# Layer norms of two passes of a fused graph network, one tile at a time or six tiles together

## What was changed

The norm of pass 6 and of pass 8 is done with `norm_six`: `finish` only adds the residual, in place in `xs`, and the mean, the centring, the squares (on ScalarE, into `hs`), the variance, the root, the scaling, and in pass 6 the second scaling and the split into three parts are each one instruction for six tiles, one step per tile, starting one tile after the six. The table of pass 6 and the output are stored six tiles at a time; the last two sixes (six tiles and two tiles) are worked off after the last tile. `root`, `variance` and `normalize` are gone.

```diff
-        return -(-tiles // (2 if p < LN_PASS else SIX if p == LN_PASS else 1))
+        return -(-tiles // (2 if p < LN_PASS else SIX if p in SIX_PASSES else 1))
...
-        return G_TILES * (NT // G_TILES - 1) if p == LN_PASS else NT - 4
+        return G_TILES * (NT // G_TILES - 1) if p in SIX_PASSES else NT - 4
...
-        def store_six(six):
-            sp.wait_ge(lo_part_made, lo_before(LN_PASS) + six.done())
+        def store_six(p, six):
+            sp.wait_ge(lo_part_made, lo_before(p) + six.done())
             sp.sem_inc(sp_ran, 1)
-            sp.dma_start(rows_of(LN_PASS + 1)[:, six.at(), :], six_stage(six)
+            if p != P_SAGE:
+                sp.dma_start(rows_of(p + 1)[:, six.at(), :], six_stage(six)).then_inc(stored[six.n % 3], 16)
+                return
+            lo, hi = six.n * SIX, min(six.n * SIX + SIX, NT - 1)
+            sp.dma_start(out[lo * P:hi * P, :].rearrange("(d p) f -> p d f", p=P), xs[:, lo:hi, :]
                          ).then_inc(stored[six.n % 3], 16)
...
-            if p == P_SAGE:
-                to = out[at.jj * P:N, :] if at.last() else out[ds(at.d() * P, P), :]
-                sp.dma_start(to, out_rows[0:LAST if at.last() else P, at.kept(), :]).then_inc(stored[at.kept()], 16)
-                return
...
-        def root(at):
-            if at.p in (P_GIN2B, P_SAGE):
-                act.wait_ge(var_made, at.i * 6 + vars_before(at.p) + at.jj + 1)
-                a_(std[:, 0:1], moments[:, 1:2], ACT.Sqrt, bias=epsilon[:, :]).then_inc(std_made, 1)
...
             if prev is not None:
-                (root if normed else high)(prev)
-            if at.p == LN_PASS and six_of(at)[0] is not None:
-                norm_six(*six_of(at))
+                high(prev)
+            if at.p in SIX_PASSES and six_of(at)[0] is not None:
+                norm_six(at.p, *six_of(at))
...
-        def variance():
-            dve.drain()
-            v.bn_stats(stats[:, :], y[:, :])
-            dve.drain()
-            v.bn_aggr(moments[:, :], stats[:, :]).then_inc(var_made, 1)
-
-        def normalize(at):
...
             elif n == 2:
-                dve.wait_ge(ch_squared, six.done())
+                dve.wait_ge(ch_squared, six.done() + centred_before(p))
                 v.reduce_sum(roots, rest, axis=AX.X).then_inc(var_made, 1)
             elif n == 3:
-                dve.wait_ge(std_made, six.done())
+                dve.wait_ge(std_made, six.done() + vars_before(p))
                 v.reciprocal(roots, std[:, six.at()])
                 dve.drain()
-                v.tensor_tensor(mine, mine, per_node(roots), ALU.mult).then_inc(row_made, 1)
+                last = v.tensor_tensor(mine, mine, per_node(roots), ALU.mult)
+                if p == P_GIN2B:
+                    dve.drain()
+                    last = v.tensor_tensor(rest, mine, per_node(rsqrt_n[:, six.at()]), ALU.mult)
+                last.then_inc(lo_part_made if p == P_SAGE else row_made, 1)
             elif n == 4:
-                dve.wait_ge(hi_made, six.done() + lo_before(LN_PASS))
-                v.tensor_tensor(rest, mine, kept[:, :, 0:H], ALU.subtract).then_inc(rest_made, 1)
+                dve.wait_ge(hi_made, six.done() + lo_before(p))
+                v.tensor_tensor(rest, mine if p == LN_PASS else rest, kept[:, :, 0:H], ALU.subtract
+                                ).then_inc(rest_made, 1)
...
-        late_parts.update({P_GIN2B: (normalize, rest_of, low_of)})
-        late_parts.update({LN_PASS: (nothing, nothing, nothing), P_GIN2A: (nothing, nothing, nothing), P_GCN: (nothing, nothing, nothing),
-                           P_SAGE: (normalize, nothing, nothing)})
+        late_parts.update({p: (nothing, nothing, nothing) for p in (LN_PASS, P_GIN2A, P_GIN2B, P_GCN, P_SAGE)})
...
             elif p == P_GIN2B:
                 dve.wait_ge(mlp_done, at.i * 6 + NT + at.jj + 1)
-                v.tensor_tensor(y[:, :], mlp[:, :], tile(xs, at), ALU.add)
-                variance()
+                v.tensor_tensor(tile(xs, at), mlp[:, :], tile(xs, at), ALU.add)
             elif p == P_SAGE:
                 dve.drain()
                 dve.wait_ge(gate_summed, turns(at))
-                v.tensor_tensor(y[:, :], ps_gate[:, 0:H], tile(xs, at), ALU.add)
-                variance()
+                v.tensor_tensor(tile(xs, at), ps_gate[:, 0:H], tile(xs, at), ALU.add)
...
-            if p == LN_PASS:
+            if p in SIX_PASSES:
                 for n in range(1, SIX + 1):
                     if n < SIX:
-                        norm_six(Six(SIXES - 2), n)
-                    norm_six(Six(SIXES - 1), n - 1)
+                        norm_six(p, Six(SIXES - 2), n)
+                    norm_six(p, Six(SIXES - 1), n - 1)
```

More of the change, by code:

```diff
@@ L288, in build @@
     cand, delta, hidT = cand_pair[:, 0:H], delta_pair[:, 0:H], gate[:, 0:P]
-    y, o, mlp = cand_pair[:, H:2 * H], cand_t[:, H:2 * H], delta_pair[:, H:2 * H]
+    o, mlp = cand_t[:, H:2 * H], delta_pair[:, H:2 * H]
     row = sb("row", [P, HID], fp32)
@@ L294, in build @@
     stage = sb("stage", [P, 3, 2, 3 * H], bf16)
-    out_rows = stage[:, :, 0, 0:2 * H].bitcast(fp32)
     stage_six = stage[:, :, :, :].rearrange("p a b f -> p (a b) f")
@@ L304, in build @@
               .rearrange("p (d f) -> p d f", f=H) for a in range(2)]
-    stats = sb("stats", [P, nc.vector.BN_STATS_DIM], fp32)
-    moments = sb("moments", [P, 2], fp32)
     std = sb("std", [P, NT], fp32)
     span_f = std[0:1, :]
-    rstd = sb("rstd", [P, 1], fp32)
     mean_all = sb("mean_all", [P, H], fp32)
@@ L484, in build @@
     LN_PASS = 3
+    SIX_PASSES = LN_PASS, P_GIN2B, P_SAGE
     def units_of(p, tiles=NT):
-        return -(-tiles // (2 if p < LN_PASS else SIX if p == LN_PASS else 1))
+        return -(-tiles // (2 if p < LN_PASS else SIX if p in SIX_PASSES else 1))
     def units_before(p, passes):
@@ L500, in vars_before, with sixes_before, centred_before @@
         return units_before(p, (LN_PASS, P_GIN2B, P_SAGE))
+    def sixes_before(p):
+        return SIXES * len([q for q in SIX_PASSES if q < p])
+    def centred_before(p):
+        return sixes_before(p) + (NCH if p == P_SAGE else 0)
     def pairs_done(at):
@@ L881, in load_msgs @@
                          .rearrange("(k u) (i f) -> (u i) k f", k=K, f=RUN_F)).then_inc(rows_back[at.two(more)], 16)
-        def store_six(six):
-            sp.wait_ge(lo_part_made, lo_before(LN_PASS) + six.done())
+        def store_six(p, six):
+            sp.wait_ge(lo_part_made, lo_before(p) + six.done())
             sp.sem_inc(sp_ran, 1)
-            sp.dma_start(rows_of(LN_PASS + 1)[:, six.at(), :], six_stage(six)
+            if p != P_SAGE:
[3 more added lines that the diff above has]
+            sp.dma_start(out[lo * P:hi * P, :].rearrange("(d p) f -> p d f", p=P), xs[:, lo:hi, :]
                          ).then_inc(stored[six.n % 3], 16)
+            if six.n == SIXES - 1:
+                sp.dma_start(out[(NT - 1) * P:N, :], xs[0:LAST, NT - 1, :]).then_inc(stored[six.n % 3], 16)
         def store_rows(at):
@@ L892, in store_rows @@
                 return
-            if p == LN_PASS:
+            if p in SIX_PASSES:
                 if at.jj >= NT - 3:
                     if at.jj != NT - 2:
-                        store_six(Six(SIXES - 1 if at.last() else SIXES - 2))
+                        store_six(p, Six(SIXES - 1 if at.last() else SIXES - 2))
                 elif at.jj > SIX and at.jj % SIX == 4:
-                    store_six(Six(at.jj // SIX - 1))
+                    store_six(p, Six(at.jj // SIX - 1))
                 return
@@ L1009, in _ @@
         for x3 in range(3):
-            sp.wait_ge(stored[x3], stored_before(NPASS, x3))
+            sp.wait_ge(stored[x3], stored_before(NPASS, x3) + (16 if x3 == (SIXES - 1) % 3 else 0))
     @block.gpsimd
@@ L1695, in high @@
             p = at.p
-            if p not in stores_of or p in (LN_PASS, P_SAGE) or waits_for_pair(at):
+            if p not in stores_of or p in SIX_PASSES or waits_for_pair(at):
                 return
@@ L1714, in middle, with norm_six @@
             a_(to[:, :, H:2 * H], frm, ACT.Copy).then_inc(mid_made, 1)
-        def norm_six(six, n):
+        def norm_six(p, six, n):
             if n == 1:
-                act.wait_ge(ch_centred, six.done())
+                act.wait_ge(ch_centred, centred_before(p) + six.done())
                 a_(hs[:, six.at(), :], xs[:, six.at(), :], ACT.Square).then_inc(ch_squared, 1)
             elif n == 2:
-                act.wait_ge(var_made, six.done())
+                act.wait_ge(var_made, vars_before(p) + six.done())
                 a_(std[:, six.at()], ln_rstd[:, six.at()], ACT.Sqrt, bias=epsilon[:, :], scale=1.0 / H
                    ).then_inc(std_made, 1)
-            elif n == 3:
-                act.wait_ge(row_made, six.done() + rows_before(LN_PASS))
+            elif n == 3 and p != P_SAGE:
+                act.wait_ge(row_made, six.done() + rows_before(p))
```

(52 more changed lines are left out.)

## The computation

```python
def _layernorm(x, axis=-1, eps=1e-05):
    m = jnp.mean(x, axis=axis, keepdims=True)
    v = jnp.var(x, axis=axis, keepdims=True)
    return (x - m) / jnp.sqrt(v + eps)

# L0: four gated steps, messages by edge type, summed by destination
x = _layernorm(x + _L0_gnn_ref(x, ..., src, dst, edge_type_4), axis=-1)
# L1: two convolutions (x + sum of neighbours, 64 -> 128 -> 128, then 128 -> 128 -> 64), relu after each
x = _layernorm(x + _L1_gnn_ref(x, edge_index, ...), axis=-1)
# L2: normalized sum of neighbours, relu, batch norm
x = _layernorm(x + _L2_gnn_ref(x, ..., edge_index), axis=-1)
# L3: feat @ W_self.T + b_self + (weighted mean of neighbours) @ W_neigh.T + b_neigh
x = _layernorm(x + _L3_gnn_ref(x, edge_weight, ..., src, dst), axis=-1)
return x
```

## Baseline

| | |
|---|---|
| median of three runs | 7859.46 us |
| the profiled execution's own time | 7843.65 us |
| its span in the profile | 7841.7 us |
| busy in the whole span | TensorE 6201.8 us (79%), VectorE 6593.8 us (84%), ScalarE 3459.2 us (44%), GpSimd 4713.4 us (60%) |
| pass 5, 5250 to 5650 us (400 us) | TensorE 276.2, VectorE 331.7, ScalarE 84.4 us busy; granted clock 0.87; DMA 0.86 |
| pass 6, 5800 to 6300 us (500 us) | TensorE 408.8, VectorE 462.2, ScalarE 200.2 us busy; granted clock 0.99; DMA 0.80 |
| pass 8, 7200 to 7700 us (500 us) | TensorE 414.8, VectorE 448.9, ScalarE 310.4 us busy; granted clock 0.93; DMA 0.75 |
| chain that ended last | VectorE 40%, TensorE 27%, DMA 13% of the span |

### One profiled run, no edit

One profiled execution on the slowest core, in us unless ns is written; L12 is line 12 of the kernel. 1 busy time (PEld: TensorE's weight loads), 2 busy tenths in 40 slices (PEclk: granted clock), 3 DMA queues, 4 the chain that ended last, 5 costly groups with the idle time before them and its releaser, 6 DMA issues.

```text
span 7841.7 us, 319419 instructions
## 1 busy us (share of the span) xinstructions
PE 6201.8 (79%) x131955; PEld 5450.9 (70%) x131956; DVE 6593.8 (84%) x14185; ACT 3459.2 (44%) x9794; POOL 4713.4 (60%) x4207
## 2 busy tenths in 40 slices
PE   3777777769988888888888878866678877756887
PEld 2444554568888887888788867766667777746777
DVE  8999999958887887888788878878889988886988
ACT  1555555544444444444455534422233432225665
POOL 2455454546665665766677666767755557655554
PEclk7899899989999999999999999988899999878998
DMA  3211121167788888888888888888888788847776
GB/s 98 87 56 62 61 65 62 55 185 210 212 218 226 218 220 227 227 221 220 231 214 217 226 250 261 265 265 266 266 243 230 227 247 258 242 138 208 210 210 176
DMA packets 940895, 1525.15 MB, mean 194 GB/s; under 512 B 339640, under 2 KB 568921, under 8 KB 936588
## 3 DMA queue, kind: packets, MB, share of 16 engines
q1 hardware_dynamic: 699820, 875.20, 38.3%
q10 hardware_dynamic: 126656, 456.61, 17.4%
q0 software_dynamic: 113056, 174.29, 12.0%
HBM read 966.21 MB, written 539.36 MB: 192 GB/s over the span
## 4 chain that ended last, share of the span: by engine, by line
DVE 40%; PE 27%; DMA 13%; DVEq 9%; issue 7%; ACT 3%; SPq 1%; POOL 0%; ACTq 0%; POOLq 0%
PE ps_agg L1329 8%; DVE work L2215 8%; DMA work<-bounce_f 7%; DVE work L2209 5%; PE ps_pair L1312 5%; DMA bounce_f<-work 4%; DVE work L2178 4%; PE ps_agg L1229 4%; DVE work L1996 4%; DVEq L2213 3%; DVE work L1988 3%; PE ps_agg L1351 2%; DVE work L2192 2%; PE ps_gate L1387 2%; DVE work L2198 1%
## 5 line engine op out<-in xcount | busy, mean ns | idle before, releaser
L1120 POOL DMA_INDIRECT work<-node_rows,work x3528 | 3896.7, 1105 | 2114.9 <-issue 1246.7
L1329 PE MATMUL ps_agg<-work 128*128 128x64 bf16 (+1 forms) x40866 | 1512.3, 197 | 531.8 <-DVE work L2215 476.7
L1312 PE MATMUL ps_pair<-rows_now,work 128*128 128x64 bf16 x44064 | 1686.6, 197 | 267.7 <-DMA work<-src_onehots 141.4
L1329 PEld LDWEIGHTS ps_agg<-work 128*128 128x128 bf16 (+1 forms) x40866 | 1419.4, 100 | 600.1 <-issue 596.0
L1312 PEld LDWEIGHTS ps_pair<-rows_now,work 128*128 128x128 fp8e4 x44064 | 1568.7, 101 | 294.3 <-issue 281.4
L1593 ACT ACTIVATE work<-ps_pair 120x512 f32<-120x512 f32 x1632 | 956.6, 587 | 1114.2 <-PE ps_pair L1312 891.0
L2209 DVE TENSOR_TENSOR work<-work 128x320 f32<-128x320 f32 (+1 forms) x1862 | 1120.7, 644 | 372.6 <-DMA work<-bounce_f 370.6
L2215 DVE TENSOR_TENSOR work<-work 128x320 f32<-128x320 f32 (+1 forms) x1862 | 1118.9, 644 | 82.1 <-issue 3.4
L2178 DVE TENSOR_TENSOR work<-iota_bf,dl_all 128x640 bf16<-128x640 bf16 (+1 forms) x1862 | 1111.0, 639 | 23.8 <-issue 16.2
L1351 PE MATMUL ps_agg<-work 128*128 128x64 bf16 x27048 | 1067.4, 195 | 56.3 <-issue 36.0
L1351 PEld LDWEIGHTS ps_agg<-work 128*128 128x128 bf16 x27048 | 966.7, 100 | 146.9 <-issue 61.5
(11 more groups left out here) (362 smaller groups left out, 9298.7 us busy)
## 6 DMA issues: line engine op xcount, KB each, us to landing
bounce_f<-work ACTq DMA_DIRECT2D x918, 480.0 KB
work<-bounce_f SPq DMA_DIRECT2D x882, 480.0 KB
work<-src_onehots SPq DMA_DIRECT2D x918, 256.0 KB
work<-node_rows,work POOLq DMA_INDIRECT x3528
hs<-grid_vals SPq DMA_DIRECT2D x49, 960.0 KB, 4.9
rows_now<-node_rows SPq DMA_DIRECT2D x35, 768.0 KB, 8.4
src_onehots<-work SPq DMA_DIRECT2D x17, 1536.0 KB, 5.1
work<-left_recs SPq DMA_DIRECT2D x882, 20.0 KB
```

The lines of the kernel that those rows point to most:

```text
L1120: pool.indirect_dma_start(out=ring[:, at.slot6() * LB + b, 0:3 * H], out_offset=None, in_=table_of(at.p), in_offset=bass.IndirectOffsetOnA ...
L1312: last = mm(to[:, a * H:(a + 1) * H], oh[s.buf()][:, EIGHT * m + a, :], rows_now[:, s.chunk() * CHUNK + EIGHT * m + a, x * H:(x + 1) * H], ...
L1329: last = mm(acc[:, to:to + H], hot, parts[0:rows, x, b, :], start=x == 0 and (b == 0 or p < P_GIN1 and b == GB // 2), stop=False)
```

## Expected

The prediction took VectorE to bound both passes, with TensorE's busy time coming near, and counted 65 us gained in each. With 12 us lost at the ends: 7859 - 130 + 12 = 7741 us, range 7695 to 7795.

## On the chip

Run time went down by 1.7%.

The kernel takes 7723.34 us (median of four runs, 7710.69 to 7736.37) against 7864.11 us for the kernel before beside it: 140.8 us less between the medians. The ratio of the runs is 0.983 with a 95% interval of 0.9809 to 0.9852, which is 116 to 150 us less. The profiled execution spans 7708.9 us.

The account below looks back on a forecast made before the run.

Parts of the forecast that it names:

- What VectorE is spared: Passes 6 and 8: dependent narrow operations go and six-tile-wide ones come, net 0.83 and 0.8 us less a tile.
- One reading behind it: Passes 6 and 8: almost all of VectorE's idle time is short gaps between dependent instructions, with no wait for DMA.
- The term that was mis-sized: Passes 6 and 8: new tiles of 5.8 and 6.4 us come near TensorE's busy time, so 65 us gained each.
- The ends: After the last tile two sixes are worked off, holding back the last reload some 8 us and the end 4 us.
- strongest way to a slower kernel: Both passes: ScalarE delivers each six late, VectorE stalls over 1 us in most tiles, about 7900 us; chance of slower 0.03.
- the right row to ask: Both passes: ScalarE reaches its root 2.0 and 2.6 us before VectorE, so squares and copies should come in time.
- its own 160 us: Passes 6 and 8, 98 tiles each: the gain if VectorE stayed the only limit, which the prediction did not expect.

## Review

### Why the prediction was right, and which sizes were off

The forecast was 7741 us, a gain of 118 us in a range from 7695 to 7795 us; measured were 7723 us, a gain of 141 us.

**Main cause.** The change takes dependent narrow operations off VectorE, which sets the pace of both passes. In the traces of the kernel before and after, pass 8 fell from 700.8 to 619.9 us and pass 6 from 649.5 to 580.7 us; with the norm for six tiles (a six) in pass 6 alone the kernel gained 75.6 us, with it in pass 8 alone 76.2 us. What is saved is for the most part the gap before an operation that needs the result of the last one, where the kernel places a drain instruction between the two. With every wide operation cut into six narrow ones that do not depend on each other, as many narrow operations a tile as before the change, pass 8 still took only 639.9 us; with a drain between those six and nothing else changed it took 691.4 us. So of pass 8's 81 us about 51 are gaps and 20 are width. The other 9 lie between the drained kernel and the one before, which has other instructions for the statistics and waits for ScalarE's root, and were not taken apart. Pass 6 took 603.2 and 686.6 us in the same two kernels. The drained one has 567 drains there against the 392 of before, so its 83 us are no measure of the gaps of before; what is shown is that 46 of pass 6's 69 us stay without the width.

**What VectorE is spared.** The prediction worked out 1.66 us less and 0.83 us more a tile in pass 6, and 1.3 us less and 0.51 us more in pass 8: net 0.83 and 0.8 us a tile. Measured over the 97 intervals: pass 8 7.22 to 6.39 us, 0.83 us; pass 6 6.70 to 5.99 us, 0.71 us, and 0.79 us with the sixes in pass 6 alone (572.7 us). The method, start-to-start distances for what goes away and durations with a gap for what comes, held. One reading behind it did not: almost all of VectorE's idle time was to be short gaps between dependent instructions, but of its 51 us idle in 500 us of pass 8 it waited 15.5 us for ScalarE's root. The sum does not suffer, as the start-to-start distances hold this wait too.

**The term that was mis-sized.** The prediction then said that it would not quite come through, because the new tiles come near TensorE's 5.45 and 6.0 us of busy time a tile, and counted 65 us for each pass. Pass 8 gave 81 us, pass 6 69 to 77 us. TensorE's busy time was no floor: in pass 8 it fell with the change from 414.8 / 69 = 6.0 to 430.1 / 78 = 5.5 us a tile, and VectorE waited for it nowhere in that stretch. With the norm of pass 8 left out on top, the pass became another 30.7 us shorter, so 6.39 us a tile was no floor yet; VectorE's first other wait was then for the DMA, 12.4 us in 500, and for TensorE it waited 2.9 us. That pass 6 came as near to 65 us as 69 us is in part luck, since what it lacks was not TensorE's: in the kernel after, VectorE waits there 11.7 us in 500 for ScalarE and for the rows of the DMA, which it did not before. Over four traces with the same pass 6 the gain is smaller where these waits are longer: 68.8 us with 11.7 us of waits in 500, 73.3 with 9.0, 76.8 with 6.2 and 76.9 with 6.1.

**The ends.** The last two sixes were to cost some 8 us at the border to pass 7 and 4 us at the end. They cost 12.5 us and 3.1 us. TensorE waits 13.0 us for the reload of rows that the last full six stores: before, those rows were stored while the last tiles ran; after, they go through the steps of both last sixes first. With the sixes in pass 8 alone the border stayed at 25.0 us, with them in pass 6 alone it was 36.8 us.

**What did not happen.** The prediction's strongest way to a slower kernel, some 7900 us, was ScalarE delivering squares, roots and copies late, with VectorE stalled over 1 us in most tiles. In 500 us of pass 6 VectorE waited 8.2 us in all for ScalarE, 5.0 us of it for what the six needs; in pass 8 not at all. Before the change ScalarE stood waiting at its root for VectorE, 2.0 and 2.6 us a tile, and this was the right row to ask. The number of stores did not matter either: with each tile of the output stored by a DMA of its own pass 8 took 621.7 us.

**The sum.** Taking the stretches with and without sixes, about 82 us in pass 8 and 69 to 77 us in pass 6 come off and 15.6 us go on: 135 to 143 us, and the medians say 140.8 us. The forecast's 118 us, 130 off and 12 on, was 23 us short because it allowed for a TensorE floor that was not met; without that allowance its own 160 us less 12 make 148 us.

The Trainium skill, VectorE: DVE Perf Modes, section on the TRN2 errata, gives (N + 151) / 0.96 ns for an f32 addition of two tensors of N elements, measured there at N of 512 and 2048, by which an estimate is 224 ns for 64 and 557 ns for 384; the traces agree, with 224 ns for the narrow centring and 558 ns for the wide one. The same section says that one large tile pays the memory latency once and many small ones pay it each; the runs agree for the 20 us of pass 8 that came from width. The section on the drain of the same page adds that a next operation that is not held starts earlier, and the two narrow kernels show how much earlier it is here without a drain instruction than with one, 0.13 against 0.30 us from start to start, which was the larger part.

### What to carry to other kernels

On a VectorE that is busy nine tenths of a stretch, count start-to-start distances and not durations: a chain of 64-wide operations that need each other, with a drain at each link, cost about 0.3 us a link here, while independent ones followed each other in 0.13 us. Collect such chains over several tiles and put one link of it into each tile, between work that does not depend on it; making the operations wide was the smaller part (20 us of pass 8 against 51). Look at the border of the stage, where the last batch is worked off with nothing to hide behind, and do not take another engine's busy time a tile, read before the change, for a fixed floor: TensorE's fell from 6.0 to 5.5 us here.

### What was not expected of the hardware

TensorE has the same instructions a tile in all these kernels, but its busy time a tile in pass 8 fell from 6.0 to 5.5 us with the change, while its granted clock rose from 0.93 to 0.99; the clock alone would bring it to 6.0 x 0.93 / 0.99 = 5.6 us (an estimate). These are windows of 500 us of pass 8 (busy us and instructions of TensorE, its weight loads, VectorE, ScalarE and GpSimd; granted clock, DMA share, GB/s). The first is from the kernel with the sixes in pass 6 alone, the second from that with them in pass 8 alone, the third from that with each wide operation cut into six narrow ones, the fourth from the same with a drain between the six:

```profile
7150.00:7650.00 500.00, 413.12 (x9391) 379.17 (x9392) 449.38 (x1304) 311.18 (x1442) 285.70 (x296) 0.94 0.76 210
```

```profile
7200.00:7700.00 500.00, 428.80 (x10633) 398.70 (x10628) 472.34 (x1243) 357.79 (x1577) 329.89 (x338) 1.00 0.82 238
```

```profile
7150.00:7650.00 500.00, 416.59 (x10285) 388.17 (x10283) 472.01 (x1450) 346.19 (x1525) 336.06 (x326) 0.99 0.80 229
```

```profile
7250.00:7750.00 500.00, 407.73 (x9438) 381.10 (x9436) 456.54 (x1334) 318.99 (x1404) 292.78 (x304) 0.92 0.75 213
```

In the second and third TensorE ran nearly throughout at the upper of its two levels, 1.2 and 2.4 GHz, in the first and fourth for less of the time. What it waited for in pass 8 (total us in 500, times, longest) changed too; this is first the kernel before (7200:7700), then the kernel after (7100:7600):

```profile
PE ps_gate L1398 <- ACT turned L1621: 48.7, 68, 1.0
PE ps_agg L1329 <- DVE work L2215: 21.0, 48, 0.7
PE ps_turn L1374 <- DVE agg_sb L2255: 15.0, 49, 0.6
```

```profile
PE ps_agg L1334 <- DVE work L2209: 58.8, 65, 1.7
```

Before, TensorE waited 48.7 us for ScalarE's copies and 36.0 us for VectorE; after, 58.8 us for VectorE and next to nothing for ScalarE. So it was not a shorter wait for VectorE that went with the higher clock, and that ScalarE's copies had come late behind its root is a likely reading that no run tests. What set the clock stays open. It was 0.99 in the third kernel and 0.93 in the kernel before with nearly the same TensorE busy time in 500 us (416.6 and 414.8), and in pass 6, where the change raised that time from 408.8 to 447.8 us, it went from 0.99 to 0.97.
